# Softmax attention: turned probability tiles return to another place, and row 6's scores stand ahead of attend 3

## What was changed

- The returned tile gets a place of its own. Row 0 comes back into `xn`, rows 1 to 5 into two tiles `back` that lie in the place of `wvo`, and rows 6 and 7 into the probability tiles as before.
- The value weights `wvo` are therefore loaded again for batch 1, after batch 0's row 5 has been split; the issue stands in SyncE's queue behind the transfers of row 6.
- A score copy for row i waits until row i - 2 has gone out to DRAM, or until its `pT_low` where that row is 6 or 7.
- TensorE does the scores of rows 6 and 7 other than pieces 7 and 4 (`first_row(3)`) ahead of attend 3, not behind it.
- ScalarE, VectorE and, for one loop, GpSimd get a new order of the same work. The loops over p are written out.

```diff
+    back = [at(f"back{i}", Z + 94208 + 4096 * i, BTOK) for i in range(2)]
...
+    IN_PLACE = 6
+
+    def p_back(i):
+
+        return xn[:, :] if i == 0 else back[i % 2][:, :] if i < IN_PLACE else probs[i % 2][:, :]
+
     def p_source(b, i):
-        t = bank(LAST_TURN[0], 2) if last_tile(b, i) else probs[i % 2][:, :]
+        t = bank(LAST_TURN[0], 2) if last_tile(b, i) else p_back(i)
         return t.rearrange("p (g n) -> p g n", g=2)
 
     def p_all(b, i):
         return TURN_DMAS * ((b * BT + i) // 2 + 1)
 
-    def probs_free(b, i):
-
-        return b * BT + i - 1
+    def probs_free(eng, b, i):
+
+        last = b * BT + i - 2
+        if last >= 0 and last % BT >= IN_PLACE:
+            eng.wait_ge(pT_lo_done, last + 1)
+        elif last >= 0:
+            eng.wait_ge(p_out[i % 2], p_all(last // BT, last % BT))
+
+    def pT_split(b, i):
+
+        return b * BT + i + 1
...
-            def weights_back():
-                Use(sp, "F1", 1).full(down_use(LAST))
+            def weights_back(b):
+                if b == 0:
+                    Use(sp, "F1", 1).full(down_use(LAST))
+                else:
+                    sp.wait_ge(pT_lo_done, pT_split(0, IN_PLACE - 1))
                 sp.dma_start(wvo[:, :], wvo_dram).then_inc(wvo_in, 16)
...
                 sp.wait_ge(p_out[i % 2], p_all(b, i))
-                dst = t[:, :].rearrange("p (m a j) -> p m a j", a=QUADS, j=SQ)
+                if i == 0:
+                    sp.wait_ge(x_34_lo, 4 * (B0 + b) + 4)
+                elif i < 3:
+                    Use(sp, "B", b).full(v_use(b, BT - 1))
+                elif i < IN_PLACE:
+                    sp.wait_ge(pT_lo_done, pT_split(b, i - 2))
+                dst = p_back(i).rearrange("p (m a j) -> p m a j", a=QUADS, j=SQ)
...
-                    weights_back()
+                    weights_back(0)
                     for b in range(BATCHES):
                         for i in range(BT - b):
                             probs_turned(b, i)
+                            if (b, i) == (0, IN_PLACE):
+                                weights_back(1)
...
@@ ScalarE: copying a score part into a probability tile @@
                     row, half = {1: (0, 0), 6: (0, 1), 7: (1, 1), 4: (1, 0)}[piece]
-                    if probs_free(b, 2 * p + row) > 0:
-                        act.wait_ge(pT_lo_done, probs_free(b, 2 * p + row))
+                    probs_free(act, b, 2 * p + row)
                     nc.scalar.activation(cols(probs[row], half), bank(4), ACT.Copy).then_inc(drained[4], 1)
...
@@ ScalarE: the new order, in place of the loop over p @@
+                part_sum(1, 1)
+                pT_high(0)
+                part_sum(6, 1)
+                softmax(2)
+                part_sum(7, 1)
+                pT_high(1)
+                part_sum(4, 1)
+                a_copy(b, 1, 0)
+                softmax(3)
+                a_copy(b, 1, 1)
+                a_highs(b, 1, 0)
+                pT_high(2)
+                s_high(b, 1, 0)
+                a_highs(b, 1, 1)
+                s_high(b, 1, 1)
+
+                part_sum(1, 2)
+                x_both(0)
+                part_sum(6, 2)
+                pT_high(3)
+                x_12_high(q, 0)
+                x_34_high(q, 0)
+                softmax(4)
+                part_sum(7, 2)
+                part_sum(4, 2)
+                part_sum(1, 3)
+                softmax(5)
+                part_sum(6, 3)
+                x_both(1)
+                pT_high(4)
+                x_12_high(q, 1)
+                x_34_high(q, 1)
+                softmax(6)
+                x_both(2)
+                pT_high(5)
+                x_12_high(q, 2)
+                part_sum(7, 3)
+                x_34_high(q, 2)
+                part_sum(4, 3)
+                pT_high(6)
+                softmax(7)
+                x_both(3)
+                if b == 1:
+                    pT_high(7)
+                x_12_high(q, 3)
+                x_34_high(q, 3)
+                if b == 0:
+                    a_copy(1, 0, 0)
+                    a_copy(1, 0, 1)
+                    pT_high(7)
+                    a_highs(1, 0, 0)
+                    s_high(1, 0, 0)
+                    a_highs(1, 0, 1)
+                    s_high(1, 0, 1)
...
@@ VectorE: the new order, in place of the loop over p @@
+                part_add(2, 1)
+                pT_low(0)
+                part_add(3, 1)
+                row_max(2)
+                p_blocks(2)
+                pT_low(1)
+                out_add(0)
+                part_add(5, 1)
+                row_max(3)
+                x_normalise(q, 0)
+                p_blocks(3)
+                for l in range(4, 8):
+                    x_stats(q, l)
+                query_parts(b, 1, 0)
+                pT_low(2)
+                query_parts(b, 1, 1)
+                out_add(1)
+
+                part_add(2, 2)
+                x_second(q, 0)
+                part_add(3, 2)
+                row_max(4)
+                x_normalise(q, 1)
+                p_blocks(4)
+                x_34_low(q, 0)
+                pT_low(3)
+                out_add(2)
+                part_add(5, 2)
+                row_max(5)
+                part_add(2, 3)
+                p_blocks(5)
+                x_normalise(q, 2)
+                part_add(3, 3)
+                x_second(q, 1)
+                pT_low(4)
+                row_max(6)
+                out_add(3)
+                p_blocks(6)
+                x_34_low(q, 1)
+                x_second(q, 2)
+                pT_low(5)
+                x_normalise(q, 3)
+                out_add(4)
+                part_add(5, 3)
+                row_max(7)
+                pT_low(6)
+                if b == 0:
+                    p_blocks(7)
+                x_34_low(q, 2)
+                out_add(5)
+                x_second(q, 3)
+                if b == 1:
+                    pT_low(7)
+                x_34_low(q, 3)
+                out_add(6)
+                if b == 0:
+                    pT_low(7)
+                    query_parts(1, 0, 0)
+                    query_parts(1, 0, 1)
+                out_add(7)
...
@@ TensorE @@
-                    if (b, i) == (0, 0):
-                        pe.wait_ge(wvo_in, 16)
+                    if i == 0:
+                        pe.wait_ge(wvo_in, 16 * (b + 1))
...
-                for p in range(4):
-                    if p < 3:
-                        first_row(p + 1)
-                    if p == 2:
-                        turn_both(2)
-                    if (b, p) == (1, 3):
-                        turn_last(7)
-                    attend(2 * p, 0, 4)
-                    if p < 3:
-                        score(7, p + 1)
-                    attend(2 * p, 4, 8)
-                    if p < 3:
-                        score(4, p + 1)
-                    if p == 0:
-                        for n in range(4):
-                            query(b, 1, n)
-                    elif p == 1:
-                        turn_both(1)
-                    elif (b, p) == (0, 3):
-                        for n in range(4):
-                            query(1, 0, n)
-                    attend(2 * p + 1)
-                    if p == 0:
-                        turn_both(0)
-                    elif p == 2:
-                        turn_both(3)
+                first_row(1)
+                attend(0, 0, 4)
+                score(7, 1)
+                attend(0, 4, 8)
+                score(4, 1)
+                for n in range(4):
+                    query(b, 1, n)
+                attend(1)
+                turn_both(0)
+                first_row(2)
+                attend(2, 0, 4)
+                score(7, 2)
+                attend(2, 4, 8)
+                score(4, 2)
+                turn_both(1)
+                first_row(3)
+                attend(3)
+                turn_both(2)
+                attend(4, 0, 4)
+                score(7, 3)
+                attend(4, 4, 8)
+                score(4, 3)
+                attend(5)
+                turn_both(3)
+                if b == 1:
+                    turn_last(7)
+                attend(6)
+                if b == 0:
+                    for n in range(4):
+                        query(1, 0, n)
+                attend(7)
```

More of the change, by code:

```diff
@@ L773, in _ @@
             sp.dma_start(sd_rows[:, :], s_down.partition_broadcast(P)).then_inc(sd_in, 16)
-            for v_use in V_USE:
-                Use(sp, "mid", 0).full(v_use)
+            for use in V_USE:
+                Use(sp, "mid", 0).full(use)
             weights(codes_da[:, :], downT[0:6 * P, :], da_in)
@@ L1069, in query_parts @@
                                             ALU.subtract).then_inc(s3_done, 1)
+                for c in range(2):
+                    n, af, sf = q_n(b, s, c), a_f[v][c], s_f[v][c]
                     pool.wait_ge(a1_hi_done, n + 1)
@@ L1092, in _ @@
             query_parts(0, 0)
-            x_rstd(B1, *range(8))
```

(21 more changed lines are left out.)

## What the kernel has to compute

```python
x = x + attn_a(layernorm(x))
x = x + ffn(layernorm(x))
x = x + attn_b(layernorm(x))     # here
x = x + ffn(layernorm(x))

def attn_b(x, W_q, W_k, W_v, W_o):
    Q, K, V = x @ W_q, x @ W_k, x @ W_v
    scores = Q @ K.T / sqrt(512)             # per batch
    return (softmax(scores) @ V) @ W_o
```

## Baseline

| | |
|---|---|
| time, median of 3 runs | 962.49 us (961.88 to 962.54) |
| profiled execution: its own time, its span | 963.81 us, 962.1 us |
| PE busy | 925.9 us (96%) |
| DVE busy | 633.0 us (66%) |
| ACT busy | 444.2 us (46%) |
| POOL busy | 430.8 us (45%) |
| mean granted TensorE clock | 0.991 |
| time from the issue of the return (probs from prob_blocks, 60 issues of 128 KB) to its landing | 3.1 us |

### One profiled run, no edit

How to read it: one execution, slowest core, us unless ns; L and a number is a source line. 1 busy time by engine, 2 the same in 40 slices (tenths; PEclk the granted TensorE clock), 3 DMA queues, 4 the chain that set the end, 5 groups by cost and what they waited for, 6 DMA issues and landing times.

```text
span 962.1 us, 13054 instructions
## 1 busy us (share of the span) xinstructions
PE 925.9 (96%) x4550; PEld 514.9 (54%) x4550; DVE 633.0 (66%) x1171; ACT 444.2 (46%) x884; POOL 430.8 (45%) x448
## 2 busy tenths in 40 slices
PE   7999999999999999999998988998889999999998
PEld 4888988888644444444443444443444444444444
DVE  7555647759777777767556676546686676766643
ACT  4443334357587535663333344223435586336630
POOL 5433424477176564665420322421334466545530
PEclk9999999999999999999999989999999999999999
DMA  9401300034301370018215445115452001920001
GB/s 320 170 5 34 132 24 21 2 88 143 120 0 45 57 120 1 1 23 131 67 22 81 74 66 88 23 28 82 66 88 45 1 1 23 151 90 1 1 30 59
DMA packets 239808, 60.70 MB, mean 63 GB/s; under 512 B 226752, under 2 KB 227072, under 8 KB 239488
## 3 DMA queue, kind: packets, MB, share of 16 engines
q1 hardware_dynamic: 239744, 59.87, 28.0%
HBM read 40.42 MB, written 19.43 MB: 62 GB/s over the span
## 4 chain that ended last, share of the span: by engine, by line
PE 79%; DVE 7%; SPq 3%; DMA 3%; ACT 2%; POOL 2%; issue 2%; DVEq 0%; ACTq 0%; POOLq 0%
PE psum L2284 45%; PE psum L2531 14%; PE psum L2533 13%; PE psum L2681 6%; DVE smax L2168 1%; DMA probs<-prob_blocks 1%; DMA bq_col<-bq 1%; DMA prob_blocks<-probs 1%; SPq L786 1%; PE psum L2333 1%; SPq L805 1%; ACT probs L1464 1%; DVE probs L2175 1%; PE psum L2418 1%; DVE ln_bn L1588 1%
## 5 line engine op out<-in xcount | busy, mean ns | idle before, releaser
L1012 POOL TENSOR_TENSOR hid<-hid,hid_hi 128x512 f32<-128x512 f32 x88 | 102.9, 1169 | 103.0 <-DVE hid_hi L1944 103.0
L2531 PE MATMUL psum<-xf,w_gu 128*128 128x512 f16 x352 | 133.8, 380 | 1.1 <-DVE yt L2026 1.1
L2531 PE MATMUL psum<-xf,w_s 128*128 128x512 f16 x264 | 100.1, 379 | 1.5 <-DVE up L1917 1.3
L2533 PE MATMUL psum<-xf,w_gu 128*128 128x512 f16 x264 | 100.0, 379 | 0.0
L2284 PE MATMUL psum<-wd_low,hid_lo 128*128 128x512 bf16 (+1 forms) x330 | 73.8, 373 | 0.0
L1331 ACT ACTIVATE hid_lo<-hid 128x512 f16<-128x512 f32 x88 | 54.9, 624 | 33.2 <-POOL hid L1012 33.2
L1008 POOL TENSOR_TENSOR hid<-up,gate 128x512 f32<-128x512 f32 x44 | 56.0, 1272 | 25.3 <-ACT gate L1326 25.3
L2533 PE MATMUL psum<-xq,w_s 128*128 128x512 f16 x176 | 66.7, 379 | 0.0
L2531 PEld LDWEIGHTS psum<-xf,w_gu 128*128 128x128 f16 x352 | 34.3, 98 | 55.6 <-ACT acc L1316 15.4
L874 POOL TENSOR_TENSOR xrstd<-xvar,minus_half 128x1 f32<-128x1 f32 x48 | 25.5, 550 | 78.2 <-DVE xvar L1592 78.2
L1326 ACT ACTIVATE gate<-gate,sg_xs 128x512 f32<-128x512 f32 x44 | 31.7, 721 | 58.5 <-DVE gate L1927 58.5
(11 more groups left out here) (348 smaller groups left out, 2427.2 us busy)
## 6 DMA issues: line engine op xcount, KB each, us to landing
prob_blocks<-probs SPq DMA_DIRECT2D x60, 128.0 KB, 2.7
probs<-prob_blocks SPq DMA_DIRECT2D x60, 128.0 KB, 3.1
turned<-blocks SPq DMA_DIRECT2D x36, 128.0 KB, 3.2
cla_wide<-cla_dram SPq DMA_DIRECT2D x16, 256.0 KB, 3.4
out<-xres SPq DMA_DIRECT2D x15, 256.0 KB, 2.0
xres<-x SPq DMA_DIRECT2D x3, 1024.0 KB, 13.3
blocks<-xn SPq DMA_DIRECT2D x24, 128.0 KB, 3.0
codes_gu<-gateT SPq DMA_DIRECT2D x1, 2816.0 KB, 11.6
```

What stands on the lines that cost most here:

```text
L1012: nc.gpsimd.tensor_tensor(hid[:, :], hid[:, :], hid_part(hid_hi, j, half), ALU.subtract).then_inc(rest_done, 1)
L2531: nc.tensor.matmul(bank(use[0]), w, x_operand(piece, k, False), start=start and k == 0, stop=False, skip_group_check=not start)
L2533: last = nc.tensor.matmul(bank(use[0]), w, x_operand(piece, k, True), start=False, stop=k == 1, skip_group_check=not start)
```

## Forecast, written ahead of the run

TensorE was taken to bound the attention stage: 22.2 us of its idle time plus 7 us of low clock made 29 us, less 7 us for waits that stay or appear, so 962.5 - 22 = 940.5 us, range 933 to 950.

## Timing with the edit

New time over old: 0.9731, so faster.

The kernel after takes 935.65 us (median of 4 runs, 935.47 to 936.09) where the kernel before took 962.18 us: 26.5 us less, ratio 0.9731, 95% interval 0.9713 to 0.9749. The span of the profiled execution falls from 962.1 to 933.7 us, by 28.4 us; that is more than 26.5 us since the profiled execution of before took 963.81 us, above its median.

What follows compares the result with a forecast made beforehand.

Steps and rivals of the forecast that it cites:

- Step 1: Attention stage, roughly 490 to 750 us: TensorE limits, and its own idle time, 22.2 us, can be won.
- the reservoir: TensorE's idle time in the attention stage, 22.2 us, plus 7 us of lower clock there: 29 us.
- Step 2: Score copies on ScalarE: 11.4 us of TensorE waits come from the returning tile; a separate place should remove all.
- Step 3: Queries: 5.0 us of TensorE waits for a copy behind softmax 3; moved ahead of it, most goes.
- Step 4: Attend 6: waits of 4.1 and 1.7 us for tile 6's low part, covered by 5.2 us of scores moved ahead.
- Step 5: Start of batch 1: the added reload of the value weights hides behind batch 0's last queries and attends.
- The allowance: Attention stage: 7 us of the 29 us left for waits that stay or appear anew.
- The other side: Score copies queue behind splits awaiting returning tiles, four per batch: about 30 us against 22 won, 970 us; slower, chance 0.04.

## Looking back

### Why the prediction was right, and where its steps were not

The prediction was 940.5 us with a range of 933 to 950; the kernel took 935.65 us. The total held because it was a sum of TensorE's idle time in a stage that TensorE limits, and nearly all of that idle time went. Of the reasons given for it, one did not hold as put and one named half of a cause. In this the total was lucky: the kernel after also holds moves that the prediction did not name, of layer norm parts and statistics on VectorE, and they cured what the named ones would have left.

**The main cause of the 26.5 us.** TensorE's waits in the attention stage fell from 22.2 to 2.8 us, and the granted clock there rose from 0.93, 0.94 and 0.97 to 1.00, worth up to 8.8 us. This came from the order of work on ScalarE, VectorE and TensorE, part of which the new place makes possible. The new place with its rule and reload, in the old order, took 962.41 us, no gain, and TensorE's waits summed to 22.1 us. Three moves of order in the old place gained 4.6 us (956.76). With the whole change in and single pieces taken back, the time rises from 935.65 to 950.89 us (splits of returned tiles ahead of score copies, which the old place requires, and with them softmax 5), 945.64 (scores of rows 6 and 7 behind attend 3), 944.03 (row pair 0's layer norm parts behind softmax 4) and 942.37 (four layer norm statistics ahead of row maximum 3, with the query copy behind softmax 3). These rises sum to 40.3 us, more than the change gave: the pieces are not independent, and while one is late the others bring little, as the two kernels with only a part of the change show. Two things are open. The whole new order in the old place was not run. And GpSimd's new order, which besides the one loop that the list of the change names also cuts two groups of `x_rstd` in half around its `query_parts`, was in every kernel with a piece taken back and was never taken back itself, so its share is not shown.

**Step 1, TensorE limits the stage and its gaps are the reservoir: right.** 19.4 of 22.2 us of idle time went. The clock went with it, as forecast; the sum had 7 us and left out a third window at 0.97, 1.65 us more.

**Step 2, the score copies waited for the returning tile, and a separate place would free them: wrong as put.** The prediction took the 11.4 us of waits for a score copy as one cause. Two of the five waits, 2.92 us each, ended with a copy that stood on ScalarE behind layer norm parts. With those parts late again in the new kernel, 2.93 us came back in each batch and the time was 944.03 us. At the first wait, 2.62 us, the tile was back by 511.21 us, when its split began, and the copy that TensorE needed came at 514.38; it stood behind that split, which itself had stood behind softmax 1 and a value copy, and with the place but the old order that wait shrank from 2.62 to 0.87 us and the rest reappeared at the next copy and the next query. The return itself comes into play only once the rest is earlier: with the place kept and ScalarE made to split tile 4 ahead of row 6's copy, score piece 6 waited 6.02 and 5.06 us, and the kernel took 950.89 us; in batch 0 the tile's return held ScalarE for 3.60 us of this. The place is a licence to reorder; it frees no time by itself.

**Step 3, the queries waited 5.0 us since the copy stood behind softmax 3: half of the cause.** The copy did stand there, but it was late because softmax 3 was, and that because VectorE had four layer norm statistics ahead of row maximum 3. The kernel after moves both. With the copy alone back behind softmax 3 it took 934.04 us, no loss. With the statistics back as well, 6.1 us of query waits returned and the time was 942.37 us. So the move of the statistics is enough without the step's own move. Whether the step's move alone would have been enough was not run; the trace of before speaks for it. The first query's last matmul started there at 530.84 us, so a copy ahead of softmax 3 could have ended near 532 us, an estimate, and TensorE was ready for it at 533.80 us.

**Step 4, rows 6 and 7 scored ahead of attend 3 bring tile 6 back in time: right in direction and size, short of a link.** The two waits for tile 6's low part, 4.1 and 1.7 us, went to 0.65 and 0 us. With the scores back behind attend 3 the kernel took 945.64 us, 10.0 us more; but most of the waits then stood earlier, 2.55 and 2.28 us at the transposes of row pair 2, since VectorE does the late scores ahead of the layer norm parts that free the bank. The step counted the 5.2 us, which tile 6 did come later, and not what else the late scores hold up.

**Step 5, the second load of the value weights hides: right.** TensorE is busy 54.18 of the 55 us in which batch 1 starts, and its only wait there, 0.82 us, is for tile 0's low part. The kernel with the place, the rule and the reload alone was no slower than before beyond the noise (962.41 against 961.32 us, ratio 0.9991 to 1.0024). The new order without the reload was not run.

**The allowance.** The sum left 7 us of 29 for waits that stay or appear; 2.8 us did. That term, 4.2 us, and the clock window left out, 1.65 us, are more than the 4.9 us by which the forecast was too slow.

**The other side did not come.** It priced score copies that queue behind splits at most of a 7.5 us return, four per batch, and called that about 30 us; eight times 7.5 us is 60 us, so its 970 us rests on half of its own price. After the change no wait of TensorE in the stage ends with a score copy; its longest wait there is 0.8 us, for a low part. Such a queue appeared only where ScalarE was made to split first, with one long wait per batch, 6.02 and 5.06 us.

The Trainium skill, page "Perfetto Trace Analysis", section "Optimization Strategy", says to find the gaps on the limiting engine and then the semaphore behind each. The traces bear it out where the search is carried on behind the first semaphore: TensorE's wait of 2.92 us that ended at 564.73 us in the kernel before was released by a score copy, and the cause stood further back, in the place of row pair 0's layer norm parts (`x_second` on VectorE and the high parts on ScalarE).

### What to carry to other kernels

Where the limiting engine waits for an in-order engine, ask of each wait what stood ahead of the releasing instruction in that engine's queue, and follow it back until something is late for a reason of its own; equal names in a list of waits can hide two causes, here two waits of 2.92 us behind layer norm parts and two of 2.62 us behind the split of a tile. A second buffer earns nothing until the program lets something pass: place alone 0 us, place with the order 26.5 us. When several queues are each a little late, a single change can merely shift the waits (22.2 us became 22.1 us with the place alone), so judge them by taking pieces back from the full reordering.

### What was not expected of the hardware

A gap of TensorE of 2.62 us cost more than its own length, by the clock. The windows of the kernel before around the gap that ended at 515.12 us:

```profile
512.50:515.10 2.60, 0.00 (x1) 0.01 (x1) 2.60 (x4) 0.83 (x2) 0.00 (x0) 1.00 0.45 75
515.10:516.00 0.90, 0.88 (x5) 0.42 (x6) 0.83 (x4) 0.00 (x0) 0.03 (x1) 1.00 1.22 198
516.30:519.30 3.00, 3.00 (x9) 1.07 (x8) 1.15 (x4) 0.60 (x1) 0.75 (x2) 0.50 0.40 63
519.70:523.00 3.30, 3.30 (x17) 1.47 (x16) 1.97 (x3) 0.44 (x1) 0.00 (x0) 1.00 0.68 107
```

The engine stood for 2.6 us, worked on at full clock for 0.9 us, and then had 0.50, the 1.2 GHz level: 9 matmuls fall in those 3.0 us, with those at the edges, where 17 do in the 3.3 us of the last window. The 3.0 us at half the clock cost 1.5 us on top of the gap. The timeline of TensorE shows it too:

```profile
516.30 0.63 PE L2681 MATMUL psum<-xs_hi,s_lo 128*128 128x512 f16 x1
516.73 0.63 PE L2681 MATMUL psum<-xs_hi,s_hi 128*128 128x512 f16 x1
...
520.04 0.38 PE L2681 MATMUL psum<-xb_hi,s_hi 128*128 128x512 f16 x1
520.26 0.38 PE L2681 MATMUL psum<-xb_lo,s_hi 128*128 128x512 f16 x1
```

The same gap of 2.62 us in batch 1 of that execution brought no fall, and neither did a gap of 3.06 us in batch 0 of the kernel after with four layer norm statistics put back ahead of row maximum 3 (granted 1.00 from 510 to 560 us), where the equal one in batch 1 did (0.97 from 640 to 690 us). So the cost of a gap varies; the clock's part here is up to 8.8 of the 28.4 us by which the profiled span fell. The Trainium skill, page "TensorE: Matmul & The Clock Gate", section "Wait — 56ns, not 53.3ns?", gives 426.7 and 215.7 ns from one 512-column matmul to the next at the two levels; the trace agrees, with 0.43 us (516.30 to 516.73) and 0.22 us (520.04 to 520.26).
